# Layer 2's experts by routed groups, and the tridiagonal form by panels in a block of its own

### What is the reference?

```python
# layer 2, feed forward: 8 experts, the best 2 of each row
top_w, top_i = jax.lax.top_k(xf @ Wg + bg, 2)
w_dense = sum(one_hot(top_i, 8) * softmax(top_w))
for e in range(8):
    h = gelu(xf @ W1[e] + b1[e])          # 128 -> 512
    out = out + w_dense[:, e:e + 1] * (h @ W2[e] + b2[e])   # 512 -> 128
# layer 3, graph stage: eigenvectors of a 256 x 256 matrix made from adj
_, U = jnp.linalg.eigh(L_norm)
agg = jnp.einsum('mn,bnd->bmd', U.T, features)
...
# layer 3, feed forward: one shared expert, and 8 private ones of which each row takes 2
```

### Which lines change?

The dense moe and its Experts are dropped. Layer 2 calls routed, as layer 3 does, without a shared expert and without an output store, and then reduce_alone, a block that does all 254 reflections with nothing else beside them. The semaphores of the indirect stores now live for the whole kernel and count on from layer 2 to layer 3. The reflections work by panels of eight: A stays as it was through a panel, the panel's vectors v and w stand side by side in S, and each new column is corrected by small sums over the panel's earlier columns (J = 2j of them in reflection j of a panel); at the panel's end the whole A gets one update, a product of rank 16 on TensorE. ScalarE has no part in it. As before, the last 126 to 128 reflections work on one of the two 128-row tiles.

```diff
 def layer_2(core, w):
-    with ExitStack() as st:
-        experts = Experts(core, st, "l2f", 8, 0, w["L2_ffn_Wg"], w["L2_ffn_bg"], ...)
-        stage_l2_gnn(core, w)
-        moe(core, "l2f", experts, 0, core.reduction)
+    stage_l2_gnn(core, w)
+    routed(core, "l2f", w["L2_ffn_Wg"], w["L2_ffn_bg"], w["L2_ffn_pack"], None, None)
+    reduce_alone(core, core.reduction, "hhb", N - 2, 7)
...
+    def tensor(self, pe):
...
+        if part == 0:
+            if n:
+                pe.wait_ge(s["hh_x"], n)
...
+            for t in tiles:
+                for i in tiles:
+                    nc.tensor.matmul(PS[:, bank, t:t + 1], self.A[:, i, t * PT:(t + 1) * PT], S[:, i, 0:1],
+                                     start=(i == tiles[0]), stop=(i == tiles[-1]))
+            for t in tiles:
+                nc.tensor.matmul(PS[:, bank, 2:3 + J], spread(S[:, t, 0:1]), S[:, t, 0:1 + J],
+                                 start=(t == tiles[0]), stop=(t == tiles[-1]))
+            nc.tensor.matmul(PS[:, bank, 32:33 + J], spread(self.upto[:, unit, k:k + 1]), S[:, unit, 0:1 + J],
+                             start=True, stop=True).then_inc(s["hh_t1"], 1)
+        elif part == 1:
+            pe.wait_ge(s["hh_y"], n + 1)
+            for t in tiles:
+                nc.tensor.matmul(PS[:, bank, 64:65], spread(S[:, t, 2 + J:3 + J]), self.y[:, t:t + 1],
+                                 start=(t == tiles[0]), stop=(t == tiles[-1]))
+            nc.tensor.matmul(PS[:, bank, 65:66], spread(self.upto[:, unit, k:k + 1]), self.y[:, unit:unit + 1],
+                             start=True, stop=True).then_inc(s["hh_t2"], 1)
+        elif part == 2:
...
+                nc.tensor.transpose(PS[0:J, bank, t * PT:(t + 1) * PT], S[:, t, 1:1 + J], self.core.ident[:, :])
+                last = nc.tensor.transpose(PS[0:J, bank, N + t * PT:N + (t + 1) * PT], self.minus[:, t, 0:J],
+                                           self.core.ident[:, :])
+            last.then_inc(s["hh_turned"], 1)
+        else:
...
+                last = nc.tensor.matmul(PS[:, bank, t * N + c0:(t + 1) * N], self.rows[0:J, 0, t * PT:(t + 1) * PT],
+                                        self.rows[0:J, 1, c0:N], start=True, stop=True)
+            last.then_inc(s["hh_product"], 1)
...
+    def vector(self, dve):
...
+        if part == 0:
+            dve.wait_ge(s["hh_t1"], n + 1)
+            v.tensor_scalar(one(0), PS[:, bank, 2:3], 1e-30, None, ALU.max).then_inc(s["hh_s0"], 1)
...
+            dve.wait_ge(s["hh_root"], n + 1)
+            behind(mark(v.reciprocal(one(4), one(2))))
+            behind(mark(v.scalar_tensor_tensor(out=one(5), in0=one(0), scalar=one(4), in1=one(2), op0=ALU.mult,
+                                               op1=ALU.add)))
+            behind(mark(v.tensor_scalar(one(6), one(5), one(3), None, ALU.mult)))
...
+            g = v.scalar_tensor_tensor(out=(self.g if J else self.y)[:, ts], in0=self.A[:, ts, k + 1], scalar=one(6),
+                                       in1=PS[:, bank, ts], op0=ALU.mult, op1=ALU.add)
+            if J:
...
+                for t in tiles:
+                    c_z = mark(v.scalar_tensor_tensor(out=self.junk[:, t, 0:J], in0=S[:, t, 1:1 + J], scalar=1.0,
+                                                      in1=self.coef[:, 0:J], op0=ALU.mult, op1=ALU.mult,
+                                                      accum_out=self.z[:, t:t + 1]))
+                behind(c_z)
+                v.tensor_tensor(self.y[:, ts], self.g[:, ts], self.z[:, ts], ALU.subtract).then_inc(s["hh_y"], 1)
...
+        elif part == 1:
...
+            dve.wait_ge(s["hh_t2"], n + 1)
+            mark(v.tensor_scalar(one(11), PS[:, bank, 64:65], one(10), None, ALU.mult))
+            behind(mark(v.tensor_scalar(one(12), PS[:, bank, 65:66], one(8), None, ALU.mult)))
...
+            v.scalar_tensor_tensor(out=S[:, ts, 0], in0=self.t2[:, ts], scalar=-1.0, in1=self.after[:, ts, k + 1],
+                                   op0=ALU.mult, op1=ALU.mult).then_inc(s["hh_x"], 1)
...
+def reduce_alone(core, red, tag, count, bank):
+
     nc = core.nc
...
+        red.host(st, tag, count, bank)
+        pieces = 2 * count + 2 * (-(-count // red.PANEL))
...
+            @block.tensor
+            def _(pe):
+                for q in range(pieces):
+                    red.tensor(pe)
...
+            @block.vector
+            def _(dve):
+                for q in range(pieces):
+                    red.vector(dve)
```

More of the change, by code:

```diff
@@ L1957, in _ @@
                     add(PAIRS - 1, c)
[L1962 to L1995, removed]
@@ L2260, in layer_2 @@
-def layer_2(core, w):
-    with ExitStack() as st:
-        experts = Experts(core, st, "l2f", 8, 0, w["L2_ffn_Wg"], w["L2_ffn_bg"],
-                          [((0, 8), [w["L2_ffn_W1"][e, :, :] for e in range(8)], w["L2_ffn_b1_col"],
-                            [w["L2_ffn_W2"][e, :, :] for e in range(8)], w["L2_ffn_b2"])])
-        stage_l2_gnn(core, w)
-        moe(core, "l2f", experts, 0, core.reduction)
+def layer_2(core, w):
+    stage_l2_gnn(core, w)
+    routed(core, "l2f", w["L2_ffn_Wg"], w["L2_ffn_bg"], w["L2_ffn_pack"], None, None)
+    reduce_alone(core, core.reduction, "hhb", N - 2, 7)
@@ L2280, with __init__ @@
 class Scratch:
-    def __init__(self, nc):
+    def __init__(self, nc, stack):
+        self.sent = stack.enter_context(nc.semaphore("routed_sent"))
+        self.put_y = [stack.enter_context(nc.semaphore(f"routed_put_y{k}")) for k in range(4)]
+        self.sent_count, self.put_count = 0, [0] * 4
         self.rows = nc.dram_tensor("routed_rows", [NE * CAP + GROUP, ROW], F32, kind="Internal").ap()
@@ L2688, in run_experts @@
     got_x = [st.enter_context(nc.semaphore(f"{tag}_got_x{k}")) for k in range(RING)]
-    put_y = [st.enter_context(nc.semaphore(f"{tag}_put_y{k}")) for k in range(YR)]
-    clear_block(core, {**s, **{f"w{k}": x for k, x in enumerate(got_w)}, **{f"x{k}": x for k, x in enumerate(got_x)},
-                       **{f"y{k}": x for k, x in enumerate(put_y)}})
+    put_y = core.scratch.put_y
+    put_first = list(core.scratch.put_count)
+    for k in range(YR):
+        core.scratch.put_count[k] += 16 * GT * ((GROUPS - 1 - k) // YR + 1)
+    put_all = list(core.scratch.put_count)
+    clear_block(core, {**s, **{f"w{k}": x for k, x in enumerate(got_w)}, **{f"x{k}": x for k, x in enumerate(got_x)}})
     w1 = lambda g, k: pk[:, g % RING, k * PT:(k + 1) * PT]
@@ L2810, in _ @@
             for k in range(YR):
[L2811 removed]
+                pool.wait_ge(put_y[k], put_all[k])
 def gather_results(core, st, tag, r, out):
@@ L2978, in __init__ @@
         self.e, self.tau = sb("e", [PT, N]), sb("tau", [PT, N])
-        self.xe = sb("xe", [PT, NT, 2])
-        self.uh, self.vb, self.vm, self.am = (sb(n, [PT, NT]) for n in ("unit_half", "v", "v_masked", "a_masked"))
-        self.p, self.pm, self.nw, self.nwm = (sb(n, [PT, NT]) for n in ("p", "p_masked", "nw", "nw_masked"))
-        self.t1, self.sc, self.half = sb("t1", [PT, NT]), sb("scalars", [PT, 16]), sb("half", [PT, 1])
-        self.vrow = sb("v_row", [PT, N + 2])
-        self.junk, self.prow, self.nwrow = (sb(n, [PT, N]) for n in ("junk", "p_row", "nw_row"))
@@ L2985, in __init__ @@
-        self.small, self.wide = 1, 7
-    def tensor_dots(self, pe, s, n, tiles):
-        nc, PS = self.core.nc, self.core.PS
-        if n:
-            pe.wait_ge(s["hh_column"], n)
-        for t in tiles:
-            last = nc.tensor.matmul(PS[:, self.small, N:N + 2], self.xe[:, t, 0:1].to_broadcast([PT, PT]),
-                                    self.xe[:, t, :], start=(t == tiles[0]), stop=(t == tiles[-1]))
-        last.then_inc(s["hh_dots"], 1)
-    def tensor_rows(self, pe, s, n, tiles):
-        nc, PS = self.core.nc, self.core.PS
-        c0 = tiles[0] * PT
-        pe.wait_ge(s["hh_v_ready"], n + 1)
-        for t in tiles:
-            last = nc.tensor.matmul(PS[:, self.small, t * PT:(t + 1) * PT],
-                                    self.vb[:, t:t + 1].to_broadcast([PT, PT]), self.core.ident[:, :],
-                                    start=True, stop=True)
-        last.then_inc(s["hh_v_row"], 1)
-        for t in tiles:
-            last = nc.tensor.matmul(PS[:, self.wide, c0:N], self.vb[:, t:t + 1].to_broadcast([PT, PT]),
-                                    self.A[:, t, c0:N], start=(t == tiles[0]), stop=(t == tiles[-1]))
-        last.then_inc(s["hh_rows"], 1)
-        pe.wait_ge(s["hh_v_kept"], n + 1)
-        for t in tiles:
-            for j in tiles:
-                last = nc.tensor.matmul(PS[:, self.small, N + 2 + t:N + 3 + t], self.A[:, j, t * PT:(t + 1) * PT],
-                                        self.vb[:, j:j + 1], start=(j == tiles[0]), stop=(j == tiles[-1]))
-        last.then_inc(s["hh_y"], 1)
@@ L3032, in vector_v @@
-    def vector_v(self, dve, s, n, k, tiles, mark):
-        v, PS, sc = self.core.nc.vector, self.core.PS, self.sc
+        W = 2 * self.PANEL
```

(205 more changed lines are left out.)

327 lines of the change are left out of this document (14 added, 313 removed).

### What did one profiled run look like?

How to read it: one execution, slowest core, us unless ns; L and a number is a source line. 1 busy time by engine, 2 the same in 40 slices (tenths; PEclk the granted TensorE clock), 3 DMA queues, 4 the chain that set the end, 5 groups by cost and what they waited for, 6 DMA issues and landing times. The chain is left out here.

```text
span 5882.7 us, 86145 instructions
## 1 busy us (share of the span) xinstructions
PE 4299.4 (73%) x25938; PEld 3287.1 (56%) x25938; DVE 3910.6 (66%) x18572; ACT 1858.5 (32%) x4781; POOL 722.1 (12%) x955
## 2 busy tenths in 40 slices
PE   6968888876798699888888888888870010675775
PEld 5746666654566588766666666565650010454564
DVE  7946666633687354487878787888879999343223
ACT  4623333322566355422222222323320000121232
POOL 1000011011000000011111110000010000146332
PEclk9968999988999899999999998999985565898998
DMA  1010000000000100000000000000000000001456
GB/s 34 1 33 1 1 1 1 1 2 9 1 1 1 46 1 1 1 1 2 1 1 1 1 1 1 1 1 1 1 1 1 1 1 1 1 26 46 147 163 194
DMA packets 84827, 107.57 MB, mean 18 GB/s; under 512 B 13064, under 2 KB 64913, under 8 KB 84369
## 3 DMA queue, kind: packets, MB, share of 16 engines
q1 hardware_dynamic: 75152, 82.89, 4.7%
q0 software_dynamic: 9216, 19.19, 0.9%
HBM read 78.68 MB, written 23.37 MB: 17 GB/s over the span
## 5 line engine op out<-in xcount | busy, mean ns | idle before, releaser
L2074 PE MATMUL PS<-xnT,l2f_w 128*128 128x512 f32 x1024 | 556.6, 670 | 0.0
L2079 PE MATMUL PS<-l2f_w,l2f_hT 128*128 128x128 f32 x4096 | 538.4, 287 | 7.0 <-DVE l2f_acc L2230 7.0
L2148 ACT ACTIVATE l2f_hT<-PS,l2f_b 128x512 f32<-128x512 f32 x512 | 351.5, 687 | 580.8 <-PE PS L2074 560.0
L2079 PEld LDWEIGHTS PS<-l2f_w,l2f_hT 128*128 128x128 f32 x4096 | 499.1, 200 | 7.4 <-issue 7.4
L3029 POOL TENSOR_TENSOR hh_scalars<-hh_scalars,hh_half 128x1 f32<-128x1 f32 x256 | 170.0, 664 | 1472.3 <-DVE hh_scalars L3040 1472.3
L1782 PE MATMUL PS<-l2g_hT,l2g_wih 128*128 128x128 f32 (+3 forms) x1152 | 304.6, 417 | 11.8 <-DVE l2g_hT L1918 11.8
L2074 PEld LDWEIGHTS PS<-xnT,l2f_w 128*128 128x128 f32 x1024 | 191.0, 208 | 139.1 <-issue 139.1
L1782 PEld LDWEIGHTS PS<-l2g_hT,l2g_wih 128*128 128x128 f32 x1152 | 220.0, 198 | 62.4 <-DVE l2g_hT L1918 19.8
L1838 ACT ACTIVATE l2g_gates<-PS,l2g_bias 128x128 f32<-128x128 f32 (+3 forms) x576 | 202.5, 424 | 157.5 <-PE PS L1788 120.2
L3003 PEld LDWEIGHTS PS<-ident,hh_v 128*128 128x128 f32 x768 | 114.4, 201 | 216.4 <-DVE hh_v L3056 203.4
L3003 PE MATMUL PS<-ident,hh_v 128*128 128x128 f32 x768 | 151.3, 309 | 98.3 <-DVE hh_v L3056 97.5
(11 more groups left out here) (689 smaller groups left out, 10871.5 us busy)
## 6 DMA issues: line engine op xcount, KB each, us to landing
l3f_pk<-L_ffn_pack_dram SPq DMA_DIRECT2D x71, 580.0 KB, 3.9
l3f_xs<-routed_rows SPq DMA_DIRECT2D x71, 132.0 KB, 2.2
l3f_yb<-routed_y SPq DMA_DIRECT2D x32, 256.0 KB, 4.4
l2f_w<-L_ffn_W_dram SPq DMA_DIRECT2D x16, 256.0 KB
out_dram<-x_resident SPq DMA_DIRECT2D x16, 256.0 KB, 4.4
l0f_inw<-L_ffn_hy_in_w_T_dram SPq DMA_DIRECT2D x1, 2336.0 KB, 8.6
routed_y<-l3f_y,l3f_slot POOLq DMA_INDIRECT x142, 3.5
routed_rows<-l3f_rows,l3f_at POOLq DMA_INDIRECT x128, 2.3
```

Source lines behind the costliest of these rows:

```text
L2074: nc.tensor.matmul(PS[:, 2 + k, :], w1[:, e, k * PT:(k + 1) * PT], core.xnT[:, :], start=True, stop=True).then_inc(s["h_psum"], 1)
L2079: last = nc.tensor.matmul(PS[:, e_bank(e), t * PT:(t + 1) * PT], hT[:, e % 2, k, t * PT:(t + 1) * PT], w2[:, e, k, :], start=(k == 0), sto ...
L2148: nc.scalar.activation(hT[:, e % 2, k, :], PS[:, 2 + k, :], ACT.Gelu, bias=b1[:, e, k:k + 1]).then_inc(s["gelu_done"], 1)
```

### How fast was the old version?

| what | value |
|---|---|
| time, median of 2 runs | 5874.16 us |
| profiled execution, its own time | 5884.38 us |
| span of the profiled execution | 5882.7 us |
| TensorE matmul busy | 4299.4 us (73%) |
| VectorE busy | 3910.6 us (66%) |
| ScalarE busy | 1858.5 us (32%) |
| GpSimd busy | 722.1 us (12%) |
| instructions | 86145 |
| memory read, written | 78.68 MB, 23.37 MB |

### What did the forecast say?

TensorE was taken to bound layer 2's dense experts before, and an exposed reflection chain to follow after: 5874 - 1915 + 630 + 2000 = 6,590, with waits 6,610 us, 8 in 10 between 6,340 and 6,870.

### Did it help?

Change in run time: +13.6%.

The changed kernel takes 6675.17 us (median of 2 runs, 6674.60 to 6675.74) against 5874.16 us: ratio 1.1364, 95% interval 1.1337 to 1.1392, so 801 us or 13.6% slower. The profiled execution spans 6673.8 us.

What follows compares the result with a forecast made beforehand.

Steps and rivals of the forecast that it cites:

- The dense part removed: Layer 2's dense experts, bound by TensorE with reflections riding beside on VectorE: about 1,915 us on the end-setting path, all removed.
- The routed experts: Layer 2's new routed path, sized from layer 3's 665 us without shared expert and output store: 630 us added.
- The block of reflections: Tridiagonal form standing alone after the routed experts, its chain exposed: about 2,000 us added, slower clock included.
- The chain at full clock: In the reflections' block: 128 at 7.2 us plus 126 at 5.8, 1,650 us, and some 110 for 32 panel updates.
- the clock's price: In the reflections' block: small TensorE load loses the clock; half speed adds up to 450 us to matmuls, 230 taken.
- The strongest other way: Reflections at 4.3 us, panel update included: block 1,090 us, kernel ends at 5,680 us; chance of over 2% faster 0.03.

### Why was the prediction right, and where its terms were off?

The main cause of the measured outcome: 254 reflections, the steps that turn the 256 x 256 matrix into tridiagonal form, are a strictly serial loop between TensorE, VectorE and GpSimd. They were moved out from beside the dense experts into a block of their own, where they take 2,040 us with nothing beside them. Leaving them out of the changed kernel gave 4635.5 us; leaving them out of the kernel before gave 5020.3 us, so beside the experts they had cost 854 us. The 1,186 us added there outweigh the 385 us that routing saves: 801 us. With the reflections in their old form (whole matrix updated each time) in the block of their own, the kernel took 6502.3 us. So 1,013 of the 1,186 us come from standing alone, and 173 from the new form by panels of eight. The new form beside the dense experts was not run.

- **The dense part removed, forecast 1,915 us.** Measured from the end of the graph stage to the last copy to x: 1,901 us. The size was right; the step behind it, that TensorE bounds this part and the reflections ride beside it, was not. Without the reflections the expert steps take some 1,050 us, TensorE busy 1004.49 of 1055.00. The old reflections alone take 1,867 us (at a granted clock of 0.51), both together 1,901 (at 0.92). This points to the loop of reflections, and not TensorE's own work, as what set the length. The total did not need this step, as the whole part goes.
- **The routed experts, forecast 630 us.** Measured 667. This term was mis-sized in two ways. It started from 665 us of layer 3, counted from 5218 us, but layer 3's feed forward begins where the graph stage's last addition to x ends, at 5199.8 us, so 18 us of opening were left out. And 35 us were taken off for the shared expert and the output store, where the two stages, 683 and 667 us, differ by 16. In the kernel before:

```profile
5199.10 0.69 DVE L3860 TENSOR_TENSOR x_resident<-x_resident,PS 128x512 f32 x1 [2.29 <-PE PS L3838]
```

  Sending the rows to their experts takes as long without the shared expert. Its transfers, in the changed kernel's layer 2 (with what GpSimd waited for before them: us, times) and in layer 3 of the kernel before:

```profile
L2116 POOL DMA_INDIRECT routed_rows<-l2f_rows,l2f_at x128: 952/958/1266, 2498.3 to 2677.7; - x128
...
  issue: 40.4, 127
  DVE l2f_at L2270: 7.3, 1
```

```profile
L2412 POOL DMA_INDIRECT routed_rows<-l3f_rows,l3f_at x128: 955/962/1262, 5225.8 to 5405.9; - x128
```

  128 issues on GpSimd last 179.4 and 180.1 us, the first with a TensorE busy 57 of 182 us, the other 153 of 188, and GpSimd waited 7.3 us for another engine. Sending is bound by GpSimd, so relieving TensorE gave nothing. This agrees with the Trainium skill, "DMA: Bandwidth & Descriptors", section "SWDGE vs HWDGE vs iDMA", by which a core of GpSimd computes the descriptors of such transfers in software; the trace shows GpSimd busy 0.96 us for each.

- **The block of reflections, forecast about 2,000 us.** Measured 2,040, by two errors that nearly cancel, so part of the closeness is luck. The chain at full clock was put too long, at 1,650 us for the reflections plus 110 for the panels: a reflection on both 128-row tiles 7.2 us, where the first pair took 6.23 at full clock (without most of the panel sums), one on a single tile 5.8 against 5.45. Measured block less the clock's price is 2,040 - 387 = 1,653 us by estimate, against 1,760. The clock was priced too low: the prediction charged 230 us of a possible 450, where the trace shows 0.50 through all 2,040 us and the estimated price is 387. That price comes from a run with idle-time matmuls on TensorE, where the clock rose: two tiles 6.23 us against 8.26 at 0.50, one tile 5.45 against 6.46. At 0.50 the array is at 1.2 GHz, one of its two levels, which by the Trainium skill, "TensorE: Matmul & The Clock Gate", section "What's actually happening", is the default that activity lifts. The run with the heavier filling, at 0.87 in the one-tile part, agrees; with half that filling TensorE was busy 905 of 1,056 us and its clock stayed at 0.50, and no run here shows what made the difference.
- **The strongest other way, 4.3 us a reflection because VectorE's updates of the matrix leave the chain.** It fell. With the old form put back, alone, the kernel took 6502.3 us. With one tile the updates had not been on the chain (5.48 us old, 6.46 panel form), and with two tiles the panel form is 0.4 us shorter than 9.13, its own added work included. The panel form costs 173 us more than the old one in the same place.
- **Not foreseen:** 13 us come back ahead of the graph stage, as the dense weights are no longer loaded there.

The direction, the size (6,610 forecast, 6,675 measured, inside 6,340 to 6,870) and the main step, an exposed chain of some 2,000 us, held. That TensorE bounded the part before, and the split of the block into chain and clock, did not.

### What carries over to other kernels?

A serial chain with little work was far cheaper beside work that fills the engines it leaves idle, and its price there is found by taking it out, not from busy shares: TensorE was 85% busy with the chain beside the experts, and the chain still cost 854 us; alone, in the same form, it cost 1,867. Before optimising a chain's operations, list which of them lie on the loop: the panel form removed VectorE work that ran under TensorE's matmul, and put two more short matmuls and 1.0 us more of VectorE ahead of the second group of matmuls. When the work that hosts a chain is to be replaced (here routing saves 385 us), the chain needs a new host in the same change. No run put the reflections beside the routed experts or another stage, so what that would give is open.

### What did the runs show of the hardware?

Filling that made TensorE busy 905.15 of 1056.00 us, with waits of 0.2 to 0.7 us left in the reflections looked at, left its clock at 0.50 over two-tile and one-tile reflections alike. With 1,536 instead of 768 columns of filling per reflection and a lead-in of 40 matmuls the block began at 1.00, went to 0.59 on average in the two-tile part and to 0.87 in the one-tile part. One-column float32 matmuls followed the clock almost in full: four took 0.95 us at 1.00 and 1.84 at 0.50. The columns hardly count in that: in the kernel before, 16 records of 128 columns took 2.03 us, 0.13 each, at a clock of 1.00, against 0.12 for each of the eight one-column records:

```profile
4362.98 2.03 PE L2079 MATMUL PS<-l2f_w,l2f_hT 128*128 128x128 f32 x16
```

Each record comes with a load of a 128 x 128 operand; that this load is the cost is an inference, as no run separates the two. And the time of the sending stage, 179 to 180 us, did not depend on TensorE's clock, 0.50 in one case and 0.94 in the other.
